# The last stage of a graph-attention and mixture-of-experts kernel: VectorE adds the two result rows of three groups of tokens, TensorE those of the other thirteen

## The edit

For groups 0, 5 and 10 VectorE adds the second row to the first in the load slot itself, with one `tensor_tensor` of 128 x 512, and ScalarE's squares and VectorE's scaling read the sum there rather than in PSUM. TensorE leaves these groups out. VectorE's sum of group 0 comes ahead of its first scaling, that of group 5 after the scaling of group 3, that of group 10 after the scaling of group 8. The slot of such a group is loaded again when the group is scaled (`z_done`), not when it is summed; the counts in the other waits follow.

```diff
--- before.py
+++ after.py
@@ -79,6 +79,7 @@
 ZRING = 8
 GOT_OWN, GOT_RING = 6, 9
 STORE_LAG = 3
+BY_VECTOR = (0, 5, 10)
 CBANKS = 4
 POOL_X = 6
 LATE_X = len(XCHUNKS) - POOL_X
@@ -120,6 +121,11 @@
 def sent(u, ring):
 
     return sum(tiles_of(v) for v in range(u % ring, u + 1, ring))
+
+
+def by_vector(g):
+
+    return sum(1 for n in BY_VECTOR if n <= g)
 
 
 def valid(pair):
@@ -299,7 +305,7 @@
         got_in = [sem(f"got_in{q}") for q in range(GOT_RING)]
         summed, square_sums, std_done, z_done, res_done = (
             sem("summed"), sem("square_sums"), sem("std_done"), sem("z_done"), sem("res_done"))
-        last_done = sem("last_done")
+        last_done, rows_added = sem("last_done"), sem("rows_added")
         res_out = [sem(f"res_out{q}") for q in range(ZRING)]
 
 
@@ -319,6 +325,10 @@
 
             q = g % GOT_RING
             return got[:, q, :, :, :] if q < GOT_OWN else got_late[q - GOT_OWN]
+
+        def sum_of(g, t):
+
+            return got_slot(g)[:, t, 0, :] if g in BY_VECTOR else psum[:, g % CBANKS, t * D:(t + 1) * D]
 
         def load_x(engine, c):
             lo, hi = XCHUNKS[c]
@@ -443,7 +453,11 @@
             def load_group(g):
                 q = g % GOT_RING
                 if g >= GOT_RING:
-                    sp.wait_ge(summed, g - GOT_RING + 1)
+                    was = g - GOT_RING
+                    if was in BY_VECTOR:
+                        sp.wait_ge(z_done, was + 1)
+                    else:
+                        sp.wait_ge(summed, was + 1 - by_vector(was))
                 sp.dma_start(got_slot(g).rearrange("p (g t) k c -> p g (t k c)", t=TPG),
                              token_v[:, g * GT // TPG:(g + 1) * GT // TPG, :]).then_inc(got_in[q], 16)
 
@@ -720,12 +734,15 @@
 
 
             def square(g):
-                act.wait_ge(summed, g + 1)
+                if g in BY_VECTOR:
+                    act.wait_ge(rows_added, by_vector(g))
+                else:
+                    act.wait_ge(summed, g + 1 - by_vector(g))
                 for t in range(GT):
                     n = g * GT + t
                     if n >= 2:
                         act.wait_ge(square_sums, n - 1)
-                    act.activation(squares[:, t % 2, :], psum[:, g % CBANKS, t * D:(t + 1) * D], ACT.Square,
+                    act.activation(squares[:, t % 2, :], sum_of(g, t), ACT.Square,
                                    accum_out=sums_v[:, g % CRING, t:t + 1]).then_inc(square_sums, 1)
 
             def deviation(g):
@@ -1246,12 +1263,21 @@
                 if g >= ZRING:
                     dve.wait_ge(res_out[slot], 16 * (g // ZRING))
                 for t in range(GT):
-                    last = v.scalar_tensor_tensor(out=z[:, slot, t, :], in0=psum[:, g % CBANKS, t * D:(t + 1) * D],
+                    last = v.scalar_tensor_tensor(out=z[:, slot, t, :], in0=sum_of(g, t),
                                                   scalar=rs3[:, q, 1, t:t + 1], in1=gamma_bc[:, :], op0=ALU.mult, op1=ALU.mult)
                 last.then_inc(z_done, 1)
 
+            def add_rows(g):
+
+                dve.wait_ge(got_in[g % GOT_RING], 16 * (g // GOT_RING + 1))
+                v.tensor_tensor(got_slot(g)[:, :, 0, :], got_slot(g)[:, :, 0, :], got_slot(g)[:, :, 1, :], ALU.add
+                                ).then_inc(rows_added, 1)
+
+            add_rows(0)
             for g in range(GROUPS):
                 scale(g)
+                if g + 2 in BY_VECTOR:
+                    add_rows(g + 2)
 
             dve.wait_ge(z_done, GROUPS)
             tiles = z[:, (GROUPS - 1) % ZRING, :, :]
@@ -1500,7 +1526,8 @@
                 hold_clock(tiles_of(u))
             hold_clock(4)
             for g in range(GROUPS):
-                add_pair(g)
+                if g not in BY_VECTOR:
+                    add_pair(g)
```

## The program it belongs to

```python
x = x + gnn(layernorm(x), adj, nodemask, W, b, a1, a2, att_b)

def ffn(x):                       # on layernorm of the line above
    topk_vals, topk_idx = top_k(x @ gate_w + gate_b, 2)
    topk_w = softmax(topk_vals)
    h = relu(einsum('bsh,ehf->bsef', x, w1) + b1)
    expert_out = einsum('bsef,efh->bseh', h, w2) + b2
    moe = sum(topk_w[..., None] * expert_out[topk_idx], axis=2)   # two rows per token
    y = x + moe
    return (y - mean(y)) / sqrt(var(y) + 1e-5) * gamma + beta

x = x + ffn(layernorm(x))
```

## Where the time went without the edit

| | |
|---|---|
| median of 3 runs (lowest to highest) | 431.44 us (429.48 to 432.69) |
| the profiled execution: its time, span in the trace | 433.62 us, 431.9 us |
| whole span, busy: TensorE, VectorE, ScalarE, GpSimd | 343.1, 294.7, 227.9, 308.3 us |
| 404 to 408 us, busy: TensorE, VectorE, ScalarE, GpSimd | 4.00, 3.18, 3.07, 2.78 us of 4.00 |
| 391 to 432 us, loads: 16 of 512 KB | 8.39 MB on queue q1 |
| 391 to 432 us, stores: 16 of 256 KB | 4.20 MB on queue q10 |

### One profiled run, no edit

How to read it: one execution, slowest core, us unless ns; L and a number is a source line. 1 busy time by engine, 2 the same in 40 slices (tenths; PEclk the granted TensorE clock), 3 DMA queues, 4 the chain that set the end, 5 groups by cost and what they waited for, 6 DMA issues and landing times.

```text
span 431.9 us, 9782 instructions
## 1 busy us (share of the span) xinstructions
PE 343.1 (79%) x2289; PEld 281.1 (65%) x2289; DVE 294.7 (68%) x1446; ACT 227.9 (53%) x704; POOL 308.3 (71%) x342
## 2 busy tenths in 40 slices
PE   3899887768788764386999688978878889989992
PEld 2677886658677663265987576867777777843441
DVE  4897999999999996345776466656646466520676
ACT  2789998868999653312334233434324334320773
POOL 6655777777777777777777777777777767771574
PEclk9999999989999976568999899999989999999997
DMA  8933554555565657799766667776777777415995
GB/s 248 299 112 112 173 173 161 171 164 167 164 205 173 184 186 222 265 295 216 229 200 190 179 196 224 210 213 191 220 215 225 222 200 215 127 31 201 392 396 187
DMA packets 61674, 88.02 MB, mean 204 GB/s; under 512 B 10213, under 2 KB 40859, under 8 KB 61490
## 3 DMA queue, kind: packets, MB, share of 16 engines
q1 hardware_dynamic: 30786, 43.45, 33.7%
q0 software_dynamic: 10720, 25.32, 16.7%
q10 hardware_dynamic: 20112, 18.63, 14.3%
HBM read 55.61 MB, written 32.73 MB: 205 GB/s over the span
## 4 chain that ended last, share of the span: by engine, by line
PE 28%; DVE 25%; issue 15%; DMA 11%; POOL 6%; ACT 4%; DVEq 1%; ACTq 1%; POOLq 0%; SPq 0%
DMA token_y<-yb,xb 6%; POOL token_y L546 6%; PE psum L1448 5%; PE psum L1437 5%; DMA xb<-sorted_x 4%; PE psum L1491 3%; PE psum L1490 3%; ACT xn L636 3%; PE psum L1349 3%; DVE i L959 2%; DVE yb L1199 2%; PE psum L1321 2%; DVE yb L1204 2%; PE psum L1339 2%; PE psum L1496 1%
## 5 line engine op out<-in xcount | busy, mean ns | idle before, releaser
L546 POOL DMA_INDIRECT token_y<-yb,xb x143 | 144.4, 1010 | 45.3 <-issue 37.4
L520 POOL DMA_INDIRECT sorted_x<-xrow,rows x128 | 123.3, 963 | 41.8 <-issue 36.3
L703 ACT ACTIVATE hid<-psum,b_sb 128x256 f32<-128x256 f32 (+1 forms) x188 | 69.1, 419 | 129.1 <-PE psum L1437 115.4
L1437 PE MATMUL psum<-xbT,w_sb 128*128 128x256 f32 (+1 forms) x376 | 85.5, 352 | 10.6 <-DVE xbT L1190 8.6
L1448 PE MATMUL psum<-w_sb,hid 128*128 x572 | 84.4, 286 | 1.7 <-ACT hid L703 1.6
L1448 PEld LDWEIGHTS psum<-w_sb,hid 128*128 128x128 f32 x572 | 77.6, 198 | 8.3 <-issue 5.6
L1199 DVE TENSOR_TENSOR yb<-psum,b_bc 128x256 f32<-128x256 f32 (+1 forms) x94 | 33.8, 360 | 65.6 <-PE psum L1448 56.1
L1437 PEld LDWEIGHTS psum<-xbT,w_sb 128*128 128x128 f32 x376 | 59.3, 197 | 21.0 <-DVE xbT L1190 17.0
L1204 DVE SCALAR_TENSOR_TENSOR yb<-yb,xb 128x128 f32<-128x128 f32 x143 | 46.0, 350 | 3.3
L1427 PE MATMUL psum<-ident_aug,xb 128*128 128x128 f32 x143 | 33.3, 290 | 15.3 <-DMA xb<-sorted_x 11.5
L1190 DVE COPY xbT<-psum 128x256 f32<-128x256 f32 (+1 forms) x94 | 33.3, 354 | 9.1 <-PE psum L1427 9.1
(11 more groups left out here) (195 smaller groups left out, 576.1 us busy)
## 6 DMA issues: line engine op xcount, KB each, us to landing
xb<-sorted_x SPq DMA_DIRECT2D x49, 258.0 KB, 3.8
w_sb<-w_dram ACTq DMA_DIRECT2D x94, 128.0 KB, 2.7
adj_in<-adj_dram SPq DMA_DIRECT2D x32, 256.0 KB
got<-token_y SPq DMA_DIRECT2D x12, 512.0 KB, 9.0
xb<-sorted_x SPq DMA_DIRECT2D x45, 129.0 KB, 2.5
out_dram<-xrow ACTq DMA_DIRECT2D x16, 256.0 KB, 4.8
xmid<-x_dram SPq DMA_DIRECT2D x6, 512.0 KB, 8.2
token_y<-yb,xb POOLq DMA_INDIRECT x143
```

What stands on the lines that cost most here:

```text
L520: pool.indirect_dma_start(sorted_x, bass.IndirectOffsetOnAxis(ap=rows[:, slot, t, k:k + 1], axis=0), xrow[:, slot, k, t, :], None).then_in ...
L546: pool.indirect_dma_start(token_y, bass.IndirectOffsetOnAxis(ap=xb[:, q, t, TO:TO + 1].bitcast(I32), axis=0), yb[:, h, t, :], None, bounds ...
L703: last = act.activation(hid[:, u % RING, c, 0:n], psum[:, 2 + u % 2, c * BT:c * BT + n], ACT.Relu, bias=b1_sb[:, c, e])
L1437: last = mm(psum[:, 2 + u % 2, c * BT:c * BT + n], w1_sb[:, u % IN_RING, c * P:(c + 1) * P], xbT[:, u % RING, 0:n], start=True, stop=True)
```

## On the chip

Run time went up by 0.71%.

The change made the kernel slower: 434.13 us median (433.59 to 437.77, 17 runs) against 431.67 us before (429.48 to 434.08, 17 runs), a ratio of 1.0071 with a 95% interval from 1.0054 to 1.0087. That is 2.5 us at the medians and 3.1 us by the ratio.

The account below looks back on a forecast made before the run. TensorE was taken to bound the last stage, with the loads right behind it: of the 5.2 us removed, 2.0 us less some 0.4 us would come, about 1.6 us (0.4%), giving 429.8 us, within 427.0 to 432.0.

Parts of the forecast that it names:

- TensorE bounds the stage, and three pairs leave its chain: Last stage: 16 gapless pairs of matmuls at 1.72 us each bound it; the change takes three off, 5.2 us.
- Three sums fit beside VectorE's scaling: Last stage: VectorE, busy 3.18 us of 4.00, has room for three sums of about 0.69 us, none in the last groups.
- TensorE can come forward by 2.0 us and then waits for data: Group 15: its load lands at about 420.4 us, TensorE came at 422.4, so only 2.0 us can be gained.
- The way to a longer time is a late load of group 14 or 15: Group 14's load waits for group 5's scaling until 411.5 us, group 15's then takes 11.5 us; kernel about 432.5 us.
- The DMA engines stand right behind TensorE: Through the last stage DMA share is 0.99 to 1.07 at up to 394 GB/s, so the full 5.2 us isn't expected.

## Looking back

### Why the prediction was wrong

The prediction was 429.8 us, 0.4% faster; measured were 434.13 us against 431.67, 0.7% slower (1.0071, 1.0054 to 1.0087). In what follows a pair is TensorE's two matmuls that sum a group, and the stage lasts from the issue of its first load to the end.

**The main cause.** VectorE's sums of groups 5 and 10 stand too late in its order, behind the scalings of groups 3 and 8. ScalarE, which takes the groups in order, sat idle for 2.00 us each time until the sum was done, which took only 0.68 us itself; the root of group 4 stands behind the squares of group 5, so VectorE waited 1.36 us for it, and TensorE for the PSUM bank which the scaling frees. With these two sums put one scaling earlier and nothing else changed, the kernel took 431.28 us, 0.9986 of before (0.9967 to 1.0005): the whole loss was gone. The stage took 40.1 us before, 43.0 us changed and 39.2 us with the sums earlier.

**The smaller cause.** The scaling of groups 5 and 10 took 2.16 us instead of 1.13. The first tile of group 5 started at 408.08 us, 0.03 us after a sum of GpSimd that ran to 409.31 us, and ended 0.14 us behind that. With gamma read from PSUM instead of SBUF all tiles took 0.34 us again, and the stage was 1.0 us shorter (42.0 us); in the kernel's time that much is not clear of noise (1.0039 of before, 1.0011 to 1.0066). The Trainium skill, "SBUF — State Buffer", section "Who interferes with whom", says that a VectorE instruction with two inputs in SBUF contends with a GpSimd instruction that reads SBUF, and that the issue order decides which of the two is blocked. This trace agrees, both ways round: 1.37 us instead of 0.34 for the VectorE tile that came second, and 1.65 us instead of 1.26 for a GpSimd sum that came second behind VectorE's sum of 0.68 us. With the sums placed earlier the hold-up was still there (1.84 us for the scaling) and cost almost nothing.

**Step by step.**

- "TensorE bounds the stage, and three pairs leave its chain": right for the kernel before. Three pairs did go, 5.2 us of work. But the first pair now waited for the load of group 1 and started 0.8 us later, and the 13 pairs that stay took 29.5 us from the first start to the last end, 7.2 us more than 13 pairs at 1.72 us, with waits for PSUM banks between them.
- "Three sums fit beside VectorE's scaling": this is the step that failed and turned the gain into a loss. It is right as a share of time (VectorE's busy time was 3.18 us of 4.00 before), and the sum took 0.68 us, as forecast from a sum of that size. But the cost of the sums was put at nothing from the busy share alone. What mattered was when they came: ScalarE needs the sum one group ahead of the next scaling. The place of two sums is worth 3.8 us of the stage (43.0 against 39.2 us), out of the 4.5 us between the forecast (1.6 us shorter) and what came (2.9 us longer); in it is the hold-up by GpSimd, which costs almost nothing in the new place.
- "TensorE can come forward by 2.0 us and then waits for data": this failed too. The limit on the way was the PSUM banks. TensorE may sum group 10 once group 6 is scaled; before, that scaling ended at 413.21 us and the first matmul of group 10 started at 413.81 us. So there were 0.6 us of slack, not 2.0. When it left out group 5, TensorE came to group 6 with its data landed and waited 1.09 us for the bank, so that the pair left out brought 0.5 us instead of 1.72. In the changed kernel the load of the last group landed 4.6 us before TensorE came to it.
- "The way to a longer time is a late load of group 14 or 15": the load of group 14 did wait for its slot until group 5 was scaled, to 410.3 us, which is 21.3 us after the first load's issue; the prediction named 411.5 us in the kernel before, 19.7 us after it. But that of group 15 behind it took 7.2 us instead of 11.5, and nothing waited for it. The kernel became slower in another way, so the 432.5 us given for this way are no hit, although they too lie above the time before. That figure is also too high by the prediction's own numbers: a last pair that ends at 424.7 instead of 424.29 us adds 0.4 us to the median of 431.44, about 431.9 us.
- "The DMA engines stand right behind TensorE": not reached in the changed kernel. With gamma in PSUM and the sums earlier, the last load landed at 419.5 us, just as TensorE came to it (419.58 us), so the data would have been the next limit. But the stage took 39.1 us there, only 1.0 us less than before, and the median was 0.9978 of before (0.995 to 1.0007), which is not clear of 1. The forecast gain of 1.6 us was not reached, as two waits for banks of 1.1 us each were left.
- Group 0: with VectorE's sum for this group alone the stage took 39.5 us, 0.6 us less than before, and the median was the same (0.9999, 0.9975 to 1.0022). Of the 1.72 us of its pair, 0.6 went into waiting for the load of group 1, as TensorE's first pair started 5.6 us after the first load's issue instead of 5.0, and 0.5 into the first two pairs, which took 1.99 us each in the chain of waits instead of 1.72.

### What to carry to other kernels

When work moves from the bounding engine to one with idle time, don't stop at its busy share: find who consumes the result, and where in that engine's fixed order the new work must stand so that the consumer never runs dry. Work taken off the bounding engine brings it forward only as far as the slack of its next wait (0.5 us of a pair of 1.72 us here): read the slack of every wait that it has, the buffers that others free for it (0.6 us) as well as its data (2.0 us). A VectorE instruction whose two operands both lie in SBUF may be held up by GpSimd; here that was visible as a maximum far above the median of the same form, 1.373 against 0.342 us.

### What the runs showed of the hardware

I had not expected that moving one operand of the scaling from PSUM to the load slot could make a tile take four times as long: of 12 tiles the median stayed at 0.342 us, and the largest was 1.373 us, ending 0.14 us behind GpSimd's sum beside it. The 52 tiles of the other groups, read from PSUM in the same run, took 0.340 to 0.352 us. Reading the other operand, gamma, from PSUM made it 0.348 us at most.
